# Six attention and feed-forward layers: softmax maxima subtracted by TensorE, and the norm's scale multiplied in after the turn

## The diff under test

Biases and scales go to other places, and the six layers get fixed PSUM banks:

- The norm's scale is no longer multiplied by token ahead of the transpose. The unscaled residual is turned by TensorE (T0, T1), or added up in turned form (z0, z1: the turned residual plus the turned attention output), and ScalarE copies it out times the norm's weight. A product of the scale column, broadcast along the free axis, with the identity (R0, R1, N0, N1) puts the scales along each row, and VectorE multiplies the two.
- The norm's bias no longer goes into the normalised tile. It is taken through the weights on TensorE: `e_bias` multiplies it with w1 (four columns, added by ScalarE with the leaky ReLU) and with wq and wv (one row of 256, put first into the sums of q and v by a product with one row of ones).
- The keys are made by token straight away and once more turned, for the maximum alone. The negated maxima of keys and queries are subtracted by bfloat16 products into the open sums of PSUM, and both exponentials read PSUM.
- `keep_busy` goes from 7, 2 and 7 products in a layer to 1, 1 and 3.

```diff
+E_PRODUCTS = {name: i + 1 for i, name in enumerate((
+    "T0", "T1", "R0", "R1", "kT", "q", "k", "v", "qs", "c", "ks", "m", "Q0", "Q1", "y0", "y1", "z0", "z1",
+    "N0", "N1", "u0", "u1", "u2", "u3", "d0", "d1"))}
+def e_product(l, name):
+    return len(E_PRODUCTS) * l + E_PRODUCTS[name] - E_PRODUCTS["R1"]
+def e_norm(l, which):
+    return T * (2 * l + which - 1)
+E_BANKS = {"q": 0, "v": 2, "kT": 3, "k": 4, "T0": 5, "T1": 6, "bias": 7, "R0": 5, "R1": 6, "c": 3, "ks": 7,
+           "m": 6, "Q0": 0, "Q1": 4, "z0": 1, "z1": 2, "y0": 3, "y1": 7, "N0": 5, "N1": 6,
...
                     mm(o[:, 0:P], d_combT[:, tile_cols(t)], fc2T).then_inc(S("d_z_mm"), 1)
                 ring["banks"] = ALL_BANKS
+            def e_claim(l, name, sem, value):
+                return claim(pe, ("e_" + name, l), sem, value, (E_BANKS[name],))
+            def e_done(ins):
+                ins.then_inc(S("e_product"), 1)
+            def e_bias(l):
+                (wqv, _), w1, _ = e_weights(l)
+                b1, b2 = (cols[:, kind * DEPTH + l:kind * DEPTH + l + 1] for kind in (1, 3))
+                pe.wait_ge(S(f"e_in{E_LOAD_OF[l]}"), 16)
+                o = e_claim(l, "bias", "e_bias", 2 * (l + 1))
+                for c in range(NF):
+                    mm(o[:, SEQ + c:SEQ + 1 + c], w1[:, tile_cols(c)], b2)
+                mm(o[0:1, 0:SEQ], b1, wqv).then_inc(S("e_bias_mm"), 1)
+            def on_columns(t, o, col):
+                return mm(o[:, 0:P], col[:, t:t + 1].to_broadcast([P, P]), ident[:, :])
             def e_layer(l):
-                (wq, wk, wv), w1, outs = e_weights(l)
+                (wqv, wk), w1, outs = e_weights(l)
+                wq, wv = wqv[:, 0:P], wqv[:, P:2 * P]
                 wo, w2 = outs[:, 0, :], outs[:, 1:1 + NF, :]
-                u = LN_OF["E"] + 2 * l
-                ln_transpose(u)
-                pe.wait_ge(S(f"e_in{E_LOAD_OF[l]}"), 16)
-                o = claim(pe, ("e_kT", l), "e_kexp", l + 1)
-                for t in range(T):
-                    wait_xnT(u, t)
-                    last = mm(o[:, tile_cols(t)], wk, xnT[:, tile_cols(t)])
-                last.then_inc(S("e_kT_mm"), 1)
-                for t in range(T):
-                    o = claim(pe, ("e_q", l, t), "e_qsub", T * l + t + 1)
-                    mm(o[:, 0:P], xnT[:, tile_cols(t)], wq).then_inc(S("e_q_mm"), 1)
-                o = claim(pe, ("e_v", l), "e_v", l + 1)
-                for t in range(T):
-                    last = mm(o[:, tile_cols(t)], xnT[:, tile_cols(t)], wv)
-                last.then_inc(S("e_v_mm"), 1)
-                for t in range(T):
-                    o = claim(pe, ("e_k", l, t), f"e_k{t}", l + 1)
-                    pe.wait_ge(S("e_kexp"), l + 1)
-                    pe.transpose(o[:, 0:P], e_kTe[:, tile_cols(t)], ident[:, :]).then_inc(S("e_k_mm"), 1)
-                o = claim(pe, ("e_c", l), "e_ctx", l + 1)
+                u = LN_OF["E"]
+                def bias_first(o, part):
+                    mm(o[:, 0:SEQ], ones[0:1, :], e_row[0:1, tile_cols(part)].unsqueeze(1).to_broadcast([1, T, P]), True, False)
+                kT = e_claim(l, "kT", "e_kmax", l + 1)
+                pe.wait_ge(S("e_bias"), 2 * l + 2)
+                v = e_claim(l, "v", "e_v", l + 1)
+                bias_first(v, 1)
+                q = e_claim(l, "q", "e_qexp", l + 1)
+                if l == 0:
+                    bias_first(q, 0)
+                    ln_transpose(u, 3)
+                else:
+                    for t in range(T):
+                        o = e_claim(l, f"T{t}", "e_zw", e_norm(l, 0) + t + 1)
+                        pe.wait_ge(S("z_sum"), 2 * T * l - T + t + 1)
+                        e_done(pe.transpose(o[:, 0:P], z[:, t, 0:P], ident[:, :]))
+                        if t == 0:
+                            bias_first(q, 0)
+                    keep_busy(kT, 1)
+                    for t in range(T):
+                        o = e_claim(l, f"R{t}", "e_xT", e_norm(l, 0) + t + 1)
+                        pe.wait_ge(S("e_rs"), e_norm(l, 0) + t + 1)
+                        e_done(on_columns(t, o, e_rs))
+                k = e_claim(l, "k", "e_kexp", l + 1)
+                def from_tokens(o, t, weights, start):
+                    return mm(o[:, tile_cols(t)], xnT[:, tile_cols(t)], weights, start, True)
+                for t in range(T):
+                    if l == 0:
+                        wait_xnT(u, t)
+                    else:
+                        pe.wait_ge(S("e_xT"), e_norm(l, 0) + t + 1)
+                    last = mm(kT[:, tile_cols(t)], wk, xnT[:, tile_cols(t)])
+                    if t == T - 1:
+                        e_done(last)
+                    last = from_tokens(q, t, wq, False)
+                    if t == T - 1:
+                        e_done(last)
+                    from_tokens(v, t, wv, False) if t == 0 else None
+                for t in range(T):
+                    from_tokens(k, t, wk, t == 0)
+                pe.wait_ge(S("ident_bf"), 1)
+                pe.wait_ge(S("e_kmax"), l + 1)
+                e_done(mm(k[:, 0:SEQ], e_km[:, :].to_broadcast([P, P]), ident_bf[:, :].unsqueeze(1).to_broadcast([P, T, P]),
+                          False, True))
+                e_done(from_tokens(v, 1, wv, False))
+                pe.wait_ge(S("e_qmax"), l + 1)
+                e_done(mm(q[:, 0:SEQ], ident_bf[:, :],
+                          e_qm[:, :, :].rearrange("p t h -> p (t h)").unsqueeze(2).to_broadcast([P, T * HE, DE]), False, True))
+                o = e_claim(l, "c", "e_ctx", l + 1)
                 pe.wait_ge(S("e_v"), l + 1)
-                for t in range(T):
-                    pe.wait_ge(S(f"e_k{t}"), l + 1)
+                pe.wait_ge(S("e_kexp"), l + 1)
+                for t in range(T):
                     last = mm(o[:, 0:P], e_v[:, t, :], e_k[:, t, :], t == 0, t == T - 1)
-                last.then_inc(S("e_c_mm"), 1)
-                o = claim(pe, ("e_ks", l), "e_krec", l + 1)
+                e_done(last)
+                o = e_claim(l, "ks", "e_krec", l + 1)
                 for t in range(T):
                     last = mm(o[:, 0:1], e_k[:, t, :], ones[:, 0:1], t == 0, t == T - 1)
-                last.then_inc(S("e_ks_mm"), 1)
-                def q_turn(t):
-                    o = claim(pe, ("e_qT", l, t), f"e_qT{t}", l + 1)
-                    pe.wait_ge(S("e_qn"), T * l + t + 1)
-                    pe.transpose(o[:, 0:P], e_qe[:, t, :], ident[:, :]).then_inc(S("e_qT_mm"), 1)
-                o = claim(pe, ("e_m", l), "e_m", l + 1)
+                e_done(last)
+                zT = [e_claim(l, f"z{t}", "e_zw", e_norm(l, 1) + t + 1) for t in range(T)]
+                pe.wait_ge(S("e_zb"), l + 1)
+                for t in range(T):
+                    mm(zT[t][:, 0:P], z[:, t, 0:P], ident[:, :], True, False)
+                o = e_claim(l, "m", "e_m", l + 1)
                 pe.wait_ge(S("e_out"), l + 1)
                 pe.wait_ge(S("e_ctx"), l + 1)
-                mm(o[:, 0:PM], e_ctx[:, :], wo).then_inc(S("e_m_mm"), 1)
-                for t in range(T):
-                    q_turn(t)
-                sums = [claim(pe, ("e_y", l, t), "z_sum", 2 * T * l + t + 1) for t in range(T)]
-                keep_busy(sums[0], 2)
+                e_done(mm(o[:, 0:PM], e_ctx[:, :], wo))
+                for t in range(T):
+                    o = e_claim(l, f"Q{t}", "e_qT", T * l + t + 1)
+                    pe.wait_ge(S("e_qn"), T * l + t + 1)
+                    e_done(pe.transpose(o[:, 0:P], e_qe[:, t, :], ident[:, :]))
+                sums = [e_claim(l, f"y{t}", "z_sum", 2 * T * l + t + 1) for t in range(T)]
+                keep_busy(sums[0], 1)
                 pe.wait_ge(S("e_m"), l + 1)
                 for t in range(T):
-                    pe.wait_ge(S(f"e_qT{t}"), l + 1)
-                    mm(sums[t][:, 0:PM], e_qT[:, tile_cols(t)], e_m[:, :]).then_inc(S("e_y_mm"), 1)
-                ln_transpose(u + 1)
-                hidden = [claim(pe, ("e_u", l, c), "e_h", NF * l + c + 1) for c in range(NF)]
-                up(u + 1, lambda c, t: hidden[c], lambda c: w1[:, tile_cols(c)], "e_u_mm")
-                y = [claim(pe, ("e_d", l, t), "z_sum", 2 * T * l + T + t + 1) for t in range(T)]
+                    pe.wait_ge(S("e_qT"), T * l + t + 1)
+                    e_done(mm(sums[t][:, 0:PM], e_qT[:, tile_cols(t)], e_m[:, :]))
+                for t in range(T):
+                    e_done(mm(zT[t][:, 0:P], e_m[:, 0:P], e_qT[:, tile_cols(t)], False, True))
+                if l + 1 < DEPTH:
+                    e_bias(l + 1)
+                for t in range(T):
+                    o = e_claim(l, f"N{t}", "e_xT", e_norm(l, 1) + t + 1)
+                    if t == 0:
+                        keep_busy(o, 3)
+                    pe.wait_ge(S("e_rs"), e_norm(l, 1) + t + 1)
+                    e_done(on_columns(t, o, e_rs))
+                hidden = [e_claim(l, f"u{c}", "e_h", NF * l + c + 1) for c in range(NF)]
```

(195 more changed lines are left out.)

30 lines of the change are left out of this document (6 added, 24 removed).

## The program it belongs to

```python
def _layernorm(x, w, b):
    m = jnp.mean(x, axis=-1, keepdims=True)
    v = jnp.mean(jnp.square(x - m), axis=-1, keepdims=True)
    return (x - m) * jax.lax.rsqrt(v + LN_EPS) * w + b

def _linear_attn(q, k, v):                     # 8 heads of 16 columns
    q = jax.nn.softmax(q, axis=-1)             # over the columns of a head
    k = jax.nn.softmax(k, axis=-2)             # over the tokens
    context = jnp.einsum('bhnd,bhne->bhde', k, v)
    return jnp.einsum('bhnd,bhde->bhne', q, context)

# DEPTH = 6, DIM = 128, FF = 512, everything in float32; for each layer:
#   z = z + _linear_attn(h @ wq, h @ wk, h @ wv) @ wo + bo,  h = _layernorm(z, ln1_w, ln1_b)
#   z = z + leaky_relu(h @ w1) @ w2,                         h = _layernorm(z, ln2_w, ln2_b)
```

## Where the time went without the edit

| | before |
|---|---|
| time, median of 3 runs | 211.91 us (211.5 to 212.09) |
| the profiled execution | 211.39 us |
| span of the slowest core in it | 209.7 us |
| spans of the 8 cores | 206.1 to 209.7 us |
| TensorE (PE) busy | 186.5 us, 89% of the span |
| TensorE weight loads (PEld) busy | 158.8 us, 76% |
| VectorE (DVE) busy | 136.1 us, 65% |
| ScalarE (ACT) busy | 91.1 us, 43% |
| GpSimd (POOL) busy | 56.0 us, 27% |
| one layer of the six (from one layer's first use of its norm to the next) | 14.4 us |

### One profiled run, no edit

The page is one execution under the profiler, slowest core; times in us unless marked ns, Lnnn a source line. Parts: engine busy times, 40 slices in busy tenths (PEclk is TensorE's granted clock), DMA queues, the critical chain, the costliest instruction groups (busy, mean ns, idle before and its releaser), DMA issues.

```text
span 209.7 us, 3814 instructions; the slowest of 8 cores (206.1 to 209.7 us)
## 1 busy us (share of the span) xinstructions
PE 186.5 (89%) x1365; PEld 158.8 (76%) x1365; DVE 136.1 (65%) x472; ACT 91.1 (43%) x232; POOL 56.0 (27%) x101
## 2 busy tenths in 40 slices
PE   6787999899789999999986897998989988989994
PEld 5676967798658668778975796887878867968892
DVE  2348659985852897854786576656666665763485
ACT  2351416722523599965663123223322331242671
POOL 4407522503521584200204221230231032212120
PEclk9999999999988999999999999999999999999998
DMA  4999993000000000000000000000000000000000
GB/s 94 330 291 331 341 330 111 2 3 2 0 3 0 0 0 3 2 3 0 3 0 0 0 3 0 2 0 5 0 0 3 0 0 2 3 0 0 3 0 25
DMA packets 1858, 9.93 MB, mean 47 GB/s; under 512 B 224, under 2 KB 880, under 8 KB 1456
## 3 DMA queue, kind: packets, MB, share of 16 engines
q1 hardware_dynamic: 1840, 9.69, 14.7%
HBM read 9.56 MB, written 0.13 MB: 46 GB/s over the span
## 4 chain that ended last, share of the span: by engine, by line
PE 54%; DVE 22%; issue 9%; ACT 7%; POOL 5%; DMA 2%; SPq 0%; DVEq 0%; POOLq 0%
PE ps L333 46%; POOL rstd L1726 3%; DVE turns L889 3%; PE ps L346 2%; DVE d_comb L1286 2%; DMA x<-in_x 2%; DVE z L889 2%; DVE xn L941 1%; ACT e_kTe L1623 1%; ACT xnT L1421 1%; DVE e_km L1338 1%; DVE b_kmax L1088 1%; DVE values L889 1%; PE ps L621 1%; DVE b_qsum L1107 1%
## 5 line engine op out<-in xcount | busy, mean ns | idle before, releaser
L333 PE MATMUL ps<-ident 128*128 128x128 f32 x328 | 45.8, 290 | 2.2 <-POOL ident L1668 1.6
L333 PEld LDWEIGHTS ps<-ident 128*128 128x128 f32 x328 | 42.8, 205 | 4.0 <-POOL ident L1668 1.6
L1726 POOL TENSOR_TENSOR rstd<-var_eps,neg_half 128x1 f32<-128x1 f32 (+1 forms) x26 | 14.7, 573 | 81.5 <-DVE var_eps L914 60.1
L1421 ACT ACTIVATE xnT<-ps,w_c 128x128 f32<-128x128 f32 x12 | 5.5, 458 | 33.1 <-PE ps L346 33.1
L333 PE MATMUL ps<-xnT,w_e 128*128 128x128 f32 x120 | 17.2, 288 | 1.4 <-ACT xnT L1421 1.1
L333 PEld LDWEIGHTS ps<-xnT,w_e 128*128 128x128 f32 x120 | 14.8, 190 | 3.8 <-issue 3.4
L346 PE MATMUL ps<-ident,xn 128*128 128x128 f32 x34 | 10.2, 312 | 7.0 <-DVE xn L941 4.2
L889 DVE TENSOR_TENSOR z<-ps,z 128x129 f32<-128x129 f32 x24 | 6.5, 290 | 12.5 <-PE ps L333 12.5
L346 PEld LDWEIGHTS ps<-ident,xn 128*128 128x128 f32 x34 | 4.7, 143 | 11.9 <-issue 5.7
L333 PE MATMUL ps<-w_e,probs 128*128 128x129 f32 x96 | 11.7, 275 | 0.0
L1643 ACT ACTIVATE probs<-ps 128x256 f32<-128x256 f32 x24 | 8.6, 383 | 7.1 <-PE ps L333 6.7
(11 more groups left out here) (268 smaller groups left out, 442.0 us busy)
## 6 DMA issues: line engine op xcount, KB each, us to landing
w_e<-in_w_e SPq DMA_DIRECT2D x1, 2505.0 KB, 28.0
w_b<-in_w_b SPq DMA_DIRECT2D x1, 2112.0 KB, 12.1
w_e<-in_w_e SPq DMA_DIRECT2D x1, 1670.0 KB, 21.1
w_e<-in_w_e SPq DMA_DIRECT2D x1, 835.0 KB, 15.8
w_d<-in_w_d SPq DMA_DIRECT2D x1, 776.0 KB, 14.0
w_f<-in_w_f SPq DMA_DIRECT2D x1, 512.0 KB, 5.2
w_c<-in_w_c SPq DMA_DIRECT2D x1, 396.5 KB, 11.8
w_a<-in_w_a SPq DMA_DIRECT2D x1, 192.0 KB, 3.5
```

Of the source, the lines that this page charges most:

```text
L333: return pe.matmul(o, lhsT, rhs, start=start, stop=stop, skip_group_check=True)
L1421: last = act.activation(xnT[:, 0:P], o, ACT.Identity, bias=b_col, scale=w_col)
L1726: return pool.tensor_tensor(o, a, half, ALU.pow)
```

## Forecast, written ahead of the run

The prediction took one chain from engine to engine as the bound, with TensorE nearly full beside it. It summed +3.5 - 0.6 + 0.6 = +3.5 us to 215.4 us, range 212.2 to 218.6.

## Measured

New time over old: 1.0698, so slower.

| | before | after |
|---|---|---|
| time, median of the runs | 211.7 us (211.48 to 212.09) | 235.59 us (225.79 to 244.87) |
| ratio, after to before | | 1.0698 (95% interval 1.0631 to 1.0765) |
| the profiled execution | 211.39 us | 225.79 us |
| span of the slowest core in it | 209.7 us (core 3) | 223.7 us (core 7) |
| spans of the 8 cores | 206.1 to 209.7 us | 220.5 to 223.7 us |

The change made the kernel 7% slower: 14.0 us in the spans.

The account below looks back on a forecast made before the run.

Parts of the forecast that it names:

- at full clock: In the six layers: TensorE was read as filling 12.91 of a layer's 14.37 us at this clock.
- TensorE is nearly full: In the six layers: TensorE is busy 12.91 of the 14.37 us of a layer, part of it filler.
- bias product: Ahead of the feed-forward: 8 one-column passes and 2 passes of 256 columns take 1.5 us on TensorE.
- The feed-forward norm: Ahead of the feed-forward: first product starts 0.7 us later, +3.5 us over five layers.
- hand-overs: Behind N0 in the feed-forward norm: 0.4 us for the multiply and these, before the first product.
- The norm between layers: Between one layer and the next: ends at 140.75 against 140.81, so no gain.
- bias row: In the norm between layers: two of these on TensorE take 1.0 us together.
- Attention: In each layer: key turn and copy go, but products and the v copy stand ahead; +0.1 us a layer, +0.6.
- The last layer's feed-forward norm: In the sixth layer: it has no bias product and wins about 0.6 us.
- The strongest way to the other side: Bias passes hide in the power wait; twelve norms give 0.4 us each, attention 0.2 more; about 206 us; faster: chance 0.18.

## Afterwards

### Why the prediction was wrong

The direction was right and the size was not. Forecast was +3.5 us with a range of 212.2 to 218.6 us; the kernel took 225.8 us, 7% more than before.

**The main cause, as measured.** The change takes the biases of the norms through the weights on TensorE, inline, in a chain where TensorE had no room. With these products left out and all else of the change kept, the kernel took 209.9 us instead of 225.8 and a layer 13.97 us instead of 16.14. Of the 14.0 us that the change cost, about 10 us are the longer chain and about 4 us are TensorE's clock: 2.8 us at the entry to the layers (18.07 us for that stretch, 15.26 with full products in place of the narrow ones there; some 0.2 us of it is that the full ones are shorter) and 1.5 us in the last layer (16.26 us, against 14.74 on the cores whose clock stayed up).

The forecast missed by some 10.5 us in two ways, and either alone would have left its range. The clock was put at nothing and cost about 4 us. The chain at full clock was mis-sized: the forecast put it at 0.8 us a layer and at 3.5 us in all, and it was 1.78 us a layer (16.14 against 14.36) and about 10 us in all.

**Right: TensorE is nearly full, and the bias product stands ahead of the scale product.** The forecast had TensorE reach the scale product of the feed-forward norm long after the power was done. In the second layer's profile that product starts at 140.68 us, and the power is done at about 139.1. With the bias product made once only, a layer lost 1.40 us of that product's 1.47.

**The step that failed: the clock.** The forecast read "at full clock" from a layer of the kernel before and kept it for the kernel after. Instead the clock went to 1.2 GHz at the entry to the layers on all eight cores, for about 7 us on six of them and about half of that on two; it fell again in the last layer on four, and in other layers on two. Ahead of the fall at the entry stood eight passes with one output column, two with one column of weights and four from a single row, with TensorE busy for 3.40 us of 4. With full 128-row, 128-column products there and the same 3.40 us, the clock stayed at 1.00 on all cores, and the stretch took 15.26 us instead of 18.07. The Trainium skill (TensorE: Matmul & The Clock Gate, Terms) has a monitor that watches how busy the engine is and gates its clock. By that rule, read with the busy time of the records, the two kernels would be alike; they had granted clocks of 0.50 and 1.00, and the measurement decides. The narrow products are not the only way to a fall: with no bias products at all, 1.4 us idle and 6 filler passes ahead of the first layer where the kernel before has 14, the clock fell there too. What it is in these stretches that brings the clock down stays open.

**The other step that failed: the length of the norms.** The feed-forward norm was mis-sized: +0.7 us forecast, +1.16 measured (3.87 against 2.71 us). The bias product itself was right, 1.47 us for 1.5. The rest was hand-overs: from the start of the scale product to the first feed-forward product it took 0.93 us where 0.65 was put, and the bias product started 0.69 us after the attention output's end where 0.5 was put.

The norm between layers was wrong: "no gain", 2.42 us forecast, 2.83 measured against 2.48 before. A bias row from one row of ones was put at 0.5 us and holds 0.62, and the same hand-over took 0.93 us for 0.65; the turns and the filler took 0.1 us less than was put. The Trainium skill (the same page, Step-by-step, on LDWEIGHTS) says that the time of a weight load follows the columns and not the rows. The trace agrees: the load from one row for 128 columns takes 0.29 us for two, the full one 0.14 for one. The whole product with one row is not cheaper than a full one either: 0.62 us, against 0.53 and 0.43 with full ones in its two places.

**Left out: the entry.** The forecast gave the first layer no price of its own. Even at full clock, with full products of nearly the same length, it takes 5.70 us from the last turn to the first layer's first product, against 4.70 before: +1.0 us.

**Nearly right: the rest.** Attention was forecast at +0.1 us a layer and measured +0.20 (5.70 against 5.50), at +0.35 in the first. The last layer's feed-forward norm, which has no bias product, was to win 0.6 us and won about 0.25. The strongest way to the other side, in which the bias passes hide in the wait for the power, didn't happen. The removed fillers were 22 passes a layer, 2.7 us at 1.73 us for 14; in their place stand 2.7 us of bias products (1.47 and two rows of 0.62) and 14 more passes of turns, turned sums and scale products, another 1.7 us at the same rate. Without the bias products both norms do win, 0.25 us ahead of the feed-forward and 0.35 between layers, and a layer is 0.39 us shorter than before.

### What to carry to other kernels

Before work is moved onto an engine that is "free" during a wait, add up the wait and the work at that very place: fillers are removable, but real products stand in the queue ahead of the one that matters. Price a product with one row or one column as a full one. And where the clock matters, don't count on narrow products to do what fillers did: see what the granted clock does at the weakest stretch of the program, not only in its steady middle.

### What the runs showed of the hardware

- Two kernels with the same TensorE busy time (3.40 of 4 us) and the same idle gap of 0.56 us, one with one-column and one-row products and one with full ones, had granted clocks of 0.50 and 1.00 in the stretch that followed.
- A float32 product of 256 columns from one row held TensorE for 0.62 us, from 128 rows for 0.53 and 0.43 us in the same two places, start to start, with the same two passes.
- Taking 0.78 us of fillers out of the feed-forward norm gave 0.66 us back in a layer at full clock, and in other layers cost up to 1.4 us through the clock. In the last layer, whose norm has no bias product, it gave nothing back (14.80 us against 14.74).
- With 1.4 us idle and 6 filler passes ahead of the first layer the granted clock fell to 0.50 on all eight cores; with 0.80 us idle and 14 filler passes, in the kernel before, it stayed at 1.00 on all eight.
